# A four-layer graph network on eight cores: layer 3 of the last graphs spread over three engines, two loads moved to the head of their queues, and a new order of the work

## The edit

- Loads: w0 now leads SyncE's queue (it led ScalarE's), so the mask row leads ScalarE's; `matrices` comes ahead of the transposed adjacency matrices of the first group.
- Head: three of the four `spread_mask` products now precede the first `interp` on PE, with their copies first on ACT; `spread_rows` comes after `attend(2, 4)`. `root_norm` on POOL is split into `root` and `shift_mean`, and where VectorE applies the norm no shift is computed any more (the first four graphs of layers 0 and 1, the last four of layer 3).
- Tail of layer 3: graphs 14 and 15 are aggregated one by one, into banks of their own. The bias enters by a product of its own (`aggregate_bias`), summed in PSUM; the scaling of graph 14 is left to VectorE, that of graph 15 goes to ScalarE (`scale_last`). The relus of pieces (12, 14) and graph 14 go to ScalarE (`relu_last`), with the degree factor multiplied in by the residual sum on VectorE; graph 15 keeps its relu and plain sum on VectorE. `norm3(12, 14)` moves from ScalarE to VectorE.
- The lists of all four engines are in a new order, in the middle too (cut below).

```diff
+ENDS = [*BACK[:-1], (LAST[0], LAST[0] + 1), (LAST[0] + 1, LAST[1])]
+RELU_ON_ACT = [12, 14]
...
+def ends(q):
+
+    return sum(a < q for a, _ in ENDS)
...
         def bank3(a):
 
-            return ps_0 if a == LAST[0] else ps_n if a >= GRAPHS - Q else ps_3
+            return {12: ps_n, 13: ps_n, 14: ps_0, 15: ps_z}.get(a, ps_3)
+
+        def out_bank(a):
+
+            return {14: ps_2, 15: ps_h}.get(a, bank3(a))
...
+        def by_vector(i, a):
+
+            return a < Q if i < 2 else i == 3 and a >= GRAPHS - Q
+
+        def shifts_to(i, q):
+
+            pieces = FRONT if i < 2 else BACK
+            return sum(a < q and not by_vector(i, a) for a, _ in pieces)
...
+            sp.dma_start(w0[:, :], w0_d).then_inc(s_w0, 16)
             load_part(0, XT, ADJ)
             load_part(0, X, X)
+            sp.dma_start(matrices[:, 0:4 * P], matrices_d[:, 0:4 * P]).then_inc(s_matrices, 16)
             load_part(0, ADJT, ADJT)
-            sp.dma_start(matrices[:, 0:4 * P], matrices_d[:, 0:4 * P]).then_inc(s_matrices, 16)
...
-                    mm = pe.matmul(col(bank3(a), q), col(y, q), w3c[:, :], start=True, stop=True)
+                    mm = pe.matmul(col(bank3(q), q), col(y, q), w3c[:, :], start=True, stop=True)
...
             def aggregate3(a, b):
 
-                pe.wait_ge(s_lin3d, back(b))
-                for q in range(a, b):
-                    mm = pe.matmul(col(bank3(a), q), part(ADJT, q, q + 1), col(lin3_d, q), start=True, stop=True)
+                pe.wait_ge(*((s_scaled, 1) if a == GRAPHS - 1 else (s_lin3d, back(b))))
+                for q in range(a, b):
+                    mm = pe.matmul(col(out_bank(a), q), part(ADJT, q, q + 1), col(lin3_d, q), start=a < LAST[0], stop=True)
                 mm.then_inc(s_out3ps, 1)
-
-            interp(0, 2); interp(2, 4); scores(0, 2); spread_mask(0); scores(2, 4); spread_mask(1); turn_prob(0, 2)
-            spread_mask(2); attend(0, 2); turn_prob(2, 4); spread_rows(); attend(2, 4); spread_mask(3); aggregate(0, 2)
...
-            pass_messages(3); weigh3(8, 12); gates_x(12, 14); gates_nmp(12, 14); aggregate3(8, 12); gates_conv(12, 14)
-            gates_x(14, 16); gates_nmp(14, 16); gates_conv(14, 16); turn_y(12, 14); weigh3(12, 14); turn_y(14, 16)
-            weigh3(14, 16); aggregate3(12, 14); aggregate3(14, 16)
+            def aggregate_bias(a, b):
+
+                pe.wait_ge(s_bias3d, back(b))
+                pe.wait_ge(s_gw2, back(b) if a == LAST[0] else back(LAST[0]))
+                pe.matmul(col(out_bank(a), a), part(ADJT, a, b), col(bias3_d, a), start=True, stop=False)
+
+
+            spread_mask(0); spread_mask(1); spread_mask(2); interp(0, 2); interp(2, 4); scores(0, 2); scores(2, 4)
+            turn_prob(0, 2); attend(0, 2); turn_prob(2, 4); attend(2, 4); spread_rows(); spread_mask(3); aggregate(0, 2)
...
+            pass_messages(3); weigh3(8, 12); taps(3, 20, 26); aggregate3(8, 12); gates_x(12, 14); gates_x(14, 16)
+            gates_nmp(12, 14); gates_conv(12, 14); gates_nmp(14, 16); gates_conv(14, 16); turn_y(12, 14); turn_y(14, 16)
+            aggregate_bias(14, 15); weigh3(12, 14); weigh3(14, 16); aggregate_bias(15, 16); aggregate3(12, 14)
+            aggregate3(14, 15); aggregate3(15, 16)
...
-                act.dma_start(w0[:, :], w0_d).then_inc(s_w0, 16)
                 act.dma_start(mask_row, mask_d).then_inc(s_mask_in, 16)
...
+            def scale_last(q):
+
+                i = q % Q
+                act.wait_ge(s_lin3ps, back(GRAPHS))
+                act.wait_ge(s_scale3, back(GRAPHS))
+                act.wait_ge(s_out3ps, ends(GRAPHS - Q))
+                act.activation(col(lin3_d, q), col(bank3(q), q), ACT.Identity, scale=scale3[:, i:i + 1]).then_inc(s_scaled, 1)
+
+            def relu_last(a, b):
+
+                act.wait_ge(s_out3ps, ends(b))
+                free(act, s_x4, b - Q)
+                act.activation(res3[:, cols(a, b)], out_bank(a)[:, cols(a, b)], ACT.Relu).then_inc(s_relu_last, 1)
...
-            fetch(); take_inter(0, 2); take_mask(0); take_inter(2, 4); exps(0, 2); take_probT(0, 2); exps(2, 4)
...
-            norm3(4, 8); gate_r(12, 14); gate_z(12, 14); take_gh(14, 16); gate_n(12, 14); gate_r(14, 16); gate_z(14, 16)
-            gate_n(14, 16); norm3(8, 12); norm2(12, 14); norm2(14, 16); norm3(12, 14)
+            fetch(); take_mask(0); take_mask(1); take_mask(2); take_inter(0, 2); take_inter(2, 4); exps(0, 2)
...
+            conv_high(3); take_gh(12, 14); take_gh(14, 16); gate_z(12, 14); gate_r(12, 14); gate_r(14, 16)
+            gate_n(12, 14); gate_z(14, 16); gate_n(14, 16); norm3(8, 12); norm2(12, 14); relu_last(12, 14)
+            scale_last(15); norm2(14, 16); relu_last(14, 15)
...
+                free(dve, s_out3ps, ends(b - Q))
+                if a == LAST[0]:
+                    i = a % Q
+                    dve.tensor_scalar(col(lin3_d, a), col(bank3(a), a), scale3[:, i:i + 1], None, ALU.mult).then_inc(s_lin3d, 1)
+                    return
                 dve.wait_ge(s_bias3d, back(b))
-                free(dve, s_out3ps, back(b - Q))
                 for q in range(a, b):
                     i = q % Q
...
             def relu3(a, b):
 
-                dve.wait_ge(s_out3ps, back(b))
+                dve.wait_ge(s_out3ps, ends(b))
                 dve.wait_ge(s_dm, 1)
                 free(dve, s_x4, b - Q)
-                dve.scalar_tensor_tensor(out=by_graph(res3[:, cols(a, b)], b - a), in0=by_graph(bank3(a)[:, cols(a, b)], b - a), scalar=0.0,
+                dve.scalar_tensor_tensor(out=by_graph(res3[:, cols(a, b)], b - a), in0=by_graph(out_bank(a)[:, cols(a, b)], b - a), scalar=0.0,
                                          in1=per_graph(dm, a, b), op0=ALU.max, op1=ALU.mult).then_inc(s_relu3, 1)
 
             def residual3(a, b):
-                dve.wait_ge(s_relu3, back(b))
                 dve.wait_ge(s_x3, b)
+                if a in RELU_ON_ACT:
+                    dve.wait_ge(s_relu_last, RELU_ON_ACT.index(a) + 1)
+                    dve.wait_ge(s_dm, 1)
+                    for q in range(a, b):
+                        ins = dve.scalar_tensor_tensor(out=col(res3, q), in0=col(res3, q), scalar=dm[:, q:q + 1], in1=col(x3, q),
+                                                       op0=ALU.mult, op1=ALU.add)
+                    ins.then_inc(s_res3, 1)
+                    return
+                dve.wait_ge(s_relu3, ends(b) - sum(x < a for x in RELU_ON_ACT))
                 dve.tensor_tensor(res3[:, cols(a, b)], res3[:, cols(a, b)], x3[:, cols(a, b)], ALU.add).then_inc(s_res3, 1)
...
-            conv_low(3); relu3(8, 12); reset_gate(12, 14); keep(12, 14); moments3(8, 12); update(12, 14)
-            reset_gate(14, 16); keep(14, 16); update(14, 16); moments(3, 8, 12); moments2(12, 14); moments2(14, 16)
-            moments(2, 12, 14); moments(2, 14, 16); scale_lin3(12, 14); scale_lin3(14, 16); relu3(12, 14)
-            residual3(12, 14); relu3(14, 16); moments3(12, 14); residual3(14, 16); moments3(14, 16); moments(3, 12, 14)
-            moments(3, 14, 16); norm3(14, 16)
...
+            scale_lin3(8, 12); conv_even(3); conv_low(3); relu3(8, 12); moments3(8, 12); moments(3, 8, 12); keep(12, 14)
+            reset_gate(12, 14); reset_gate(14, 16); update(12, 14); keep(14, 16); update(14, 16); moments2(12, 14)
+            moments2(14, 16); moments(2, 12, 14); moments(2, 14, 16); scale_lin3(12, 14); scale_lin3(14, 16)
+            residual3(12, 14); relu3(15, 16); moments3(12, 14); residual3(14, 15); residual3(15, 16); moments3(14, 16)
+            moments(3, 12, 14); moments(3, 14, 16); norm3(12, 14); norm3(14, 16)
...
-            def root_norm(i, a, b):
+            def root(i, a, b):
...
                 pool.wait_ge(s_var[i], n)
                 pool.tensor_tensor(rstd[i][:, c], var[i][:, c], half[:, 0:b - a], ALU.pow).then_inc(s_rstd[i], 1)
+
+            def shift_mean(i, a, b):
+
+                lo, n = slot(i, a), pieces_to(i, b)
+                c = slice(lo, lo + b - a)
                 pool.wait_ge(s_mv[i], n)
                 held()
                 pool.tensor_scalar(minus_mean[i][:, c], mv[i][:, c, 0], -1.0, 0.0, ALU.mult, ALU.add).then_inc(s_mean[i], 1)
                 pool.wait_ge(s_rstd[i], n)
-                pool.wait_ge(s_mean[i], n)
+                pool.wait_ge(s_mean[i], shifts_to(i, b))
                 pool.tensor_tensor(shift[i][:, c], minus_mean[i][:, c], rstd[i][:, c], ALU.mult).then_inc(s_shift[i], 1)
...
-            clear(); affine_forms(); root_norm(0, 0, 2); root_norm(0, 2, 4); bias_x1(0, 2); bias_x1(2, 4)
-            tap_sums(SUM_A); tap_sums(SUM_B); root_norm(1, 0, 2); root_norm(1, 2, 4); distance_rows(0); low_parts(ODD_A)
...
-            root_norm(3, 4, 8); bias3(12, 14); residual3(8, 12); bias3(14, 16); root_norm(3, 8, 12)
-            root_norm(2, 12, 14); scale_bias3(12, 14); root_norm(2, 14, 16); scale_bias3(14, 16); root_norm(3, 12, 14)
-            root_norm(3, 14, 16)
```

(97 more changed lines are left out.)

22 lines of the change are left out of this document (removed).

## The computation

```python
def reference(x, adj, nodemask, ...):
    # layer 0: masked attention over adj
    inter = x @ W; sim = (inter @ x.T) * adj; sim = where(mask, sim, -1e30)
    x = _layernorm(x + softmax(sim) @ x)
    # layer 1: adj @ (x @ weight) + bias
    x = _layernorm(x + adj @ (x @ w1) + b1)
    # layer 2: 1x1 conv, 17-tap conv, distance-weighted messages, GRU gates
    x = _layernorm(x + gru(relu(conv(x)), exp(-dist) * adj @ relu(x @ w_msg + b_msg), x))
    # layer 3: degree-normalised adjacency
    d = sum(adj, -1) ** -0.5                  # 0 where the degree is 0
    out = relu((adj * d[:, None] * d[None, :]) @ (x @ w3 + b3))
    return _layernorm(x + out)
```

## The kernel as it stood

| quantity | value |
|---|---|
| time, median of 3 runs | 152.25 us (152.19 to 152.33) |
| profiled execution: its own time | 152.34 us |
| profiled execution: span of the slowest core (core 1) | 150.5 us |
| spans of the 8 cores | 147.8 to 150.5 us |
| PE busy | 124.6 us (83% of the span) |
| DVE / ACT / POOL busy | 90.8 / 81.4 / 79.2 us |

### One profiled run, no edit

One profiled execution on the slowest core, in us unless ns is written; L12 is line 12 of the kernel. 1 busy time (PEld: TensorE's weight loads), 2 busy tenths in 40 slices (PEclk: granted clock), 3 DMA queues, 4 the chain that ended last, 5 costly groups with the idle time before them and its releaser, 6 DMA issues.

```text
span 150.5 us, 2704 instructions; the slowest of 8 cores (147.8 to 150.5 us)
## 1 busy us (share of the span) xinstructions
PE 124.6 (83%) x805; PEld 108.4 (72%) x805; DVE 90.8 (60%) x330; ACT 81.4 (54%) x189; POOL 79.2 (53%) x161
## 2 busy tenths in 40 slices
PE   0097949779999999999999999999999999982510
PEld 0064528436998998899997889998889999971400
DVE  0124353898798934578787059737449686597561
ACT  3015661249795498854367980633968075851702
POOL 7005029712899870695067648266082876235422
PEclk9999999999999999999999999999999999999555
DMA  2999993000000000000000000000000100100102
GB/s 55 197 302 307 326 360 131 2 0 0 7 2 0 4 0 0 0 0 7 0 0 0 0 0 4 0 2 0 0 7 8 64 0 4 68 2 0 72 0 70
DMA packets 2466, 7.52 MB, mean 50 GB/s; under 512 B 530, under 2 KB 915, under 8 KB 1939
## 3 DMA queue, kind: packets, MB, share of 16 engines
q1 hardware_dynamic: 2160, 7.28, 15.3%
q10 hardware_dynamic: 292, 0.08, 0.3%
HBM read 6.31 MB, written 1.05 MB: 49 GB/s over the span
## 4 chain that ended last, share of the span: by engine, by line
PE 69%; issue 10%; POOL 7%; DMA 5%; DVE 4%; ACT 2%; DVEq 0%; POOLq 0%; ACTq 0%
PE ps_n L385 6%; PE ps_n L387 6%; PE ps_n L386 6%; DMA w<-in_w 5%; PE ps_r L385 4%; PE ps_r L386 4%; PE ps_r L387 4%; POOL rstd L1171 4%; PE ps L445 3%; PE ps L452 2%; PE ps L513 2%; PE ps L434 2%; PE ps L616 2%; PE ps_h L385 1%; PE ps_z L387 1%
## 5 line engine op out<-in xcount | busy, mean ns | idle before, releaser
L1171 POOL TENSOR_TENSOR rstd<-var,half 128x4 f32<-128x4 f32 (+1 forms) x20 | 17.9, 895 | 23.7 <-DVE var L867 15.7
L792 ACT ACTIVATE x<-res,shift,rstd 128x128 f32<-128x128 f32 x38 | 15.8, 491 | 10.3 <-POOL shift L1177 10.3
L385 PE MATMUL ps_n<-h_hi,w_hi 128*128 128x256 f32 x72 | 21.1, 293 | 0.3 <-issue 0.3
L387 PE MATMUL ps_n<-h_hi,w_lo 128*128 128x256 f32 x72 | 20.5, 285 | 0.0
L386 PE MATMUL ps_n<-h_lo,w_hi 128*128 128x256 f32 x72 | 20.5, 285 | 0.0
L385 PEld LDWEIGHTS ps_n<-h_hi,w_hi 128*128 128x128 f32 x72 | 13.6, 189 | 1.0 <-issue 1.0
L386 PEld LDWEIGHTS ps_n<-h_lo,w_hi 128*128 128x128 f32 x72 | 13.6, 189 | 0.1
L387 PEld LDWEIGHTS ps_n<-h_hi,w_lo 128*128 128x128 f32 x72 | 13.6, 189 | 0.0
L852 DVE BATCH_NORM_STATS2 stats<-res 128x6 f32<-128x128 f32 x48 | 10.7, 281 | 0.4
L1199 POOL TENSOR_TENSOR h_lo<-h,h_hi 128x512 fp32r<-128x512 f32 x3 | 4.2, 1397 | 11.9 <-ACT h_hi L726 11.9
L385 PE MATMUL ps_r<-h_hi,w_hi 128*128 128x264 f32 x32 | 9.7, 302 | 0.0
(11 more groups left out here) (267 smaller groups left out, 400.4 us busy)
## 6 DMA issues: line engine op xcount, KB each, us to landing
inputs<-in_inputs SPq DMA_DIRECT2D x3, 1024.0 KB, 17.4
staging<-in_conv SPq DMA_DIRECT2D x1, 1152.0 KB, 12.5
out<-x SPq DMA_DIRECT2D x3, 256.0 KB, 2.0
staging<-in_gates SPq DMA_DIRECT2D x1, 576.0 KB, 14.9
inputs<-in_inputs SPq DMA_DIRECT2D x1, 512.0 KB, 6.7
inputs<-in_inputs SPq DMA_DIRECT2D x2, 256.0 KB, 8.6
matrices<-in_matrices SPq DMA_DIRECT2D x1, 256.0 KB, 8.9
out<-x SPq DMA_DIRECT2D x2, 128.0 KB, 1.8
```

Source lines behind the costliest of these rows:

```text
L385: pe.matmul(ps, wh, hi, start=start, stop=False)
L387: return pe.matmul(ps, wl, hi, start=False, stop=stop)
L792: act.activation((col2 if i == 0 else col)(out, q), (col2 if i < 2 else col)(src, q), ACT.Identity, bias=shift[i][:, j:j + 1], scale=rstd[ ...
L1171: pool.tensor_tensor(rstd[i][:, c], var[i][:, c], half[:, 0:b - a], ALU.pow).then_inc(s_rstd[i], 1)
```

## On the chip

Change in run time: -3.0%.

The kernel after takes 147.64 us (147.33 to 147.85, 4 runs) where the kernel before takes 152.23 us: ratio 0.9696, 95% interval 0.9678 to 0.9714.

A forecast was written before the change was run, and what follows sets the result against it. The middle was taken as bound by TensorE (86.77 of 87.20 us busy), head and tail as chains of short links. 152.25 - 0.8 - 0.9 = 150.55 us, stated as 150.7 us, range 149.6 to 152.0.

The forecast's parts named there:

- the head was summed at 0.8 us: Head: earlier attention of graphs 2 and 3 and uncomputed shifts, against mask products placed first; counted as -0.8 us.
- the three mask products at the front: Head: mask products ahead of the first product start the first graphs later; set against the gain, without a size.
- the second pair would start less late than the first: Head: mask products in front delay the first graphs, but the second pair less; no size of its own.
- The bias rows: Head: they hold TensorE from 17.03 to 18.69 us; moved behind the attention of graphs 2 and 3, up to 1.1 us.
- The shifts no longer computed in the head: Head: shifts that GpSimd no longer computes bring a further few tenths of a us.
- The middle: Middle: TensorE is nearly full, so the new order gives at most 0.4 us and can lose some; counted 0.
- The tail: 0.9 us forecast: Tail: shorter waits for the last piece's norm and a shift left out, less added instructions; -0.9 us.
- The wait for the power of an earlier piece and for the shift: Tail: norm of piece (14, 16) waits on GpSimd for both; about 0.3 and 0.4 us.
- The shift left out between the last two powers: Tail: the last power starts at 146.81 us, directly after its neighbour's shift, which is left out; 0.4 us.
- The added instructions: Tail: one more relu and sums by graph cost 0.2 us.
- The scaling on two engines: Tail: scaling of two graphs, 0.74 us, is split, but graph 15's waits on ScalarE behind a relu; counted as nothing.

The follow-up runs named there:

- the tail alone: Kernel before with the kernel after's functions and lists from the last group's messages on, first four graphs' shifts left out too: 151.58 us, ratio 0.9948.

## Review

### Why the prediction was wrong

The direction was right and the size was not: 1.55 us forecast (150.7 us), 4.6 us measured (147.64 us), below the range that began at 149.6 us. The main cause of the measured outcome is the head: the mask row is loaded first, its three products and copies run while TensorE still waits for the inputs, and the bias rows stand behind the attention of graphs 2 and 3. The kernel before with only these changes (loads, and the first calls of TensorE and ScalarE) takes 149.13 us, 0.9787 of before, which is 3.2 of the 4.6 us. The rest is the tail.

- **The step that failed: the head was summed at 0.8 us, and it gives 3.2 us.** The prediction set the three mask products at the front against the gain, as a delay of the first graphs, and had no term for the moved load that makes them free. With w0 moved to the other queue the mask row lands at 2.8 instead of 7.0 us on core 1, and the first product starts at 7.22 us, by the inputs, with the mask products already done. With w0 put back ahead of the mask row, and all else new, the first product starts at up to 10.0 us and the time is 149.73 us: this one load order is worth about 2 us in the new kernel. In the old lists the new order of the loads is worth nothing that can be measured (152.15 us, ratio 0.9986, interval 0.9971 to 1.0001).
- **A wait that was not counted.** Before, the first mask copy on ScalarE (11.31 us) stood ahead of the operand copy of the second pair (11.81 us), so that pair's scores started at 12.24 us, though their operand's product had ended at 9.70 us; after, they start at 9.91 us. From the first product to these scores it is 4.61 us before and 2.69 us after, and from the first product to the attention of graphs 2 and 3 it is 10.99 us before and 8.09 us after, both on core 1. Of these 2.9 us, 0.97 us is the bias rows and the other 1.93 us is the first mask product and its copy. The prediction said only that the second pair would start less late than the first.
- **The bias rows: right.** 1.1 us at most was said; moved alone they gave 0.97 us in the head and 151.3 us in time (ratio 0.9943).
- **The shifts no longer computed in the head: nothing arrives.** "A few tenths" were counted on top. Before, VectorE's norm of graphs 2 and 3 did wait 0.58 us for its power, which GpSimd computed behind the shift of graphs 0 and 1, and the second aggregation of layer 1 started 1.19 us after the first; after, it starts 0.98 us after it. But the first aggregation does not come earlier for it (4.29 us after the attention of graphs 2 and 3 before, 4.26 us after), and with the new loads and first calls but all shifts still computed this stretch is as short (4.26 us) and the middle as long (111.09 us).
- **The middle: right.** 0 was counted for its new order. On core 1 it lasts 111.13 us before and 111.13 us after.
- **The tail: 0.9 us forecast, 1.86 us on core 1.** The wait for the power of an earlier piece and for the shift was put at 0.7 us; the scale of the last piece comes 0.47 us earlier, with y 0.2 us later than before, so that link gives 0.68 us. The shift left out between the last two powers was put at 0.4 us and gives 0.44 us. The added instructions were put at a cost of 0.2 us and cost less than 0.1 us. The scaling on two engines, counted as 0, gives 0.14 us. What the sum lacked is the last aggregation, 0.74 us: it runs graph by graph (0.49 and 0.39 us, where two graphs took 1.22 us), and it runs at a granted clock near 1.00 instead of 0.50, that is at 2.4 instead of 1.2 GHz. A product of 128x128 takes 275 instead of 421 ns there.
- **The clock's part of it.** In the kernel before, core 1, TensorE is busy 0.16, 0.41 and 0.48 us in the three microseconds from 135 on and then idle, and the granted clock falls in the next one, from 138 to 139 us, before the aggregations. The new tail has bias products and does both pieces' products with the weights behind them, so that TensorE is full in the microsecond from 134 on, and the clock falls only at 139 us, when the aggregations are done. Twelve products without use in the old tail hold the clock up as well, on all eight cores, and shorten that tail from 16.45 to about 16.0 us (152.0 us, ratio 0.9972, interval 0.9960 to 0.9984). The Trainium skill, "TensorE: Matmul & The Clock Gate", Part 1, says of the clock that the default state is the throttled one and that activity releases it; the run with the added products agrees. The new products alone are no guarantee: on core 3 of the new kernel the same products fill TensorE, and the clock falls to 0.50 in the middle of them, at 133 us. Why there and not on core 1 is not shown. The tail of core 3 lasts 15.43 us instead of 14.60 us. So about 1.0 us of the tail's gain is there at either clock and up to 0.8 us is the clock's. That 1.0 us is close to the 0.9 us of the sum partly by luck: at the low clock the aggregation ahead takes 1.22 instead of 0.71 us, so ScalarE's relu and the scaling behind it come 0.5 us later, and the aggregation graph by graph, for which there was no term, makes up for it.
- **What is left open.** Head and tail together would give 3.2 + 1.85 = 5.05 us; 4.6 us arrive. The 3.2 us have an interval of 2.7 to 3.8 us, so the difference is within the noise of the head's part. The profiled execution shows one source of it: core 2 of the kernel after loses nothing in the middle (111.13 us) nor in the tail (14.57 us), and its span of 145.9 us is 4.6 us below 150.5 us, because its first inputs landed late and its first product started at 7.85 us, where in the run with the loads and first calls alone the slowest core started at 7.42 us. The slowest core, 5, reaches 146.0 us in another way. It was 0.7 us ahead of core 1 at the end of the head, by faster products, and spent 112.34 us in the middle instead of 111.1. Its timeline shows one reduction of the logits of 1.36 us, where the median is 0.29 us, beside a weight split on GpSimd that began 0.1 us before it and took 1.32 us; TensorE then waits for the exponentials behind it. On core 1 the last of these four reductions was on its way when GpSimd began, and nothing is lost.

### What to carry to other kernels

When a diff moves loads, work out anew when each operand lands before pricing calls that wait for it: a small early operand turned three products from an obstacle into work done in idle time, and neither half of that change did anything like the whole alone: the loads alone gave nothing measurable, and with the row still late the new lists lost about 2 us of their gain. In an in-order list, look for calls that belong to nobody in the chain (spreading a mask or bias rows) between two links of it, on the copying engine too: moving the bias rows behind one such link gave 0.97 us of their 1.66 us, and one mask product with its copy, out of the way, gave 1.93 us. A milestone such as "first product to attention" should be compared between cores with the same product durations. In a tail with sparse products, read the granted clock beside the durations: when work is spread or added there, the clock can move and with it the price of every product left.

### What the runs showed of the hardware

- An 8 KB row waits long behind larger transfers. Issued first, at 0.73 us, the mask row has landed by 2.81 us on core 1; issued at 1.16 us, behind 64 KB of its own queue and beside 512 KB of SyncE's, it lands at 7.01 us (at 5.06 to 7.01 us on the eight cores). The 64 KB of w0 land 2.3 us after their issue at the head of SyncE's queue, and 6.9 us after it on ScalarE's, issued within 0.01 us of the same time. The Trainium skill, "DMA: Bandwidth & Descriptors", section "Issuing engines are not separate DMA queues", says that transfers of all issuing engines run on the same 16 DMA engines and interleave; these landing times agree.
- The granted clock of the profile's rows reads 1.00 in the head of most cores, though a 128x128 product takes 421 ns there, its duration at 0.50 in the tail (275 ns at 1.00 elsewhere). On cores 3 and 5 of the kernel after the column falls to 0.50 from 14 us on, and the products of the first attention, before that, take 0.68 us for four instead of 1.20 us; the other cores, whose column reads 1.00 throughout the head, are the slower ones. Durations tell the clock in the head, the column does not.
- An instruction of VectorE can take as long as one of GpSimd beside it that began first. In the kernel after, core 5 (timeline of VectorE, then of GpSimd):

```profile
34.53 1.36 DVE L951 CUSTOM_DVE_ANT_0 logit<-logit,mask_add 128x128 f32<-128x128 f32 x1
```

```profile
34.42 1.32 POOL L1214 TENSOR_TENSOR w_lo<-staging,w_hi 128x512 fp32r<-128x512 f32 x1
```

  The Trainium skill, "SBUF — State Buffer", section "Who interferes with whom", says that the two share a port pair under an exclusive lock, and that a VectorE instruction with two inputs in SBUF, as this one has, contends with a GpSimd instruction that reads SBUF; the row of 1.36 us beside one of 1.32 us agrees. Such a meeting hangs on tenths of a microsecond: it is there on core 5 and not on core 1.
- Cores of one execution differ. In the kernel after the clock fell before the first aggregation of the tail on core 3 alone (clock 0.50 from 133 us on), and with the tail alone on five of eight cores the tail took 15.15 to 15.43 us, with 14.61 to 14.81 us on the other three, the same program on each.
